# A two-block graph network kernel: source table in tiles of 128 rows by 512 columns, row stores and table stores split into two pieces

## The chip, the cores and the metric

The kernel runs as one program on one core of one Trainium2 chip. The core has TensorE (PE, matmuls, with a separate record for weight loads, PEld), VectorE (DVE), ScalarE (ACT), GpSimd (POOL) and SyncE (SP, which here does nothing but wait and issue DMAs), and 16 DMA engines that all of its transfers share. The metric is device microseconds of one launch, from the first instruction to the last. Three runs of the kernel before gave a median of 3380.68 us (3373.27 to 3386.21).

## The reference

The graph has 50,000 nodes with 128 features and 50,000 edges, sorted by destination. An attention block comes first, then a three-layer mean-aggregation block, each with a residual and a layer norm around it:

```python
h_src_e = (x @ W_src).reshape(N, 8, 16)[src]
e = leaky_relu(h_src_e + (x @ W_dst).reshape(N, 8, 16)[dst], 0.2)
s = einsum('ehd,hd->eh', e, attn)                 # softmax over the edges of one dst
out = segment_sum(h_src_e * alpha, dst) @ W_out + b_out + x
x = layernorm(x + layernorm(out) * gamma + beta)
x0 = x
for l in range(3):
    m = relu(concat([x[dst], x[src]]) @ psi_w[l] + psi_b[l])
    agg = segment_sum(m, dst) / max(deg, 1)
    x = relu(concat([x, agg]) @ phi_w[l] + phi_b[l]) + x
x = layernorm(x0 + x @ dp_w + dp_b)
```

## The kernel before

All numbers are fp32. The program has five stages, one after the other, with a semaphore (`phase_done`) between them: every engine waits for it before it goes on, and SP raises it only when the stage's last stores have landed.

**Table stage.** `hs_table = x @ W_src` is written to HBM, row by row, so that later stages can gather rows by `src`. The work goes in 100 tiles of 500 nodes: SP loads `xt_in` (128 feature partitions by 500 columns of the transposed `x`), PE makes four products of 125 nodes each into one PSUM bank (eight matmul instructions in the trace), ACT copies the bank to `hs_out` (125 partitions by 4 by 128), SP stores `hs_out` as 500 rows of 512 bytes. There are three buffers for `xt_in`, three for `hs_out`, two banks. SP's turn is: wait until the matmuls of tile i-3 are done, load tile i, wait for ACT's copy of tile i-3, store tile i-3 (lines 452 to 457). Beside it DVE and POOL cut the sorted edges into 500 blocks of at most 128 edges and make tables of them (`masks`, `dloc_r`). After the last tile SP stores these (lines 289 and 290, 125 partitions each) and waits for them (line 291); PE turns some of them.

**Attention stage.** 125 batches of 400 nodes and four edge blocks, as a software pipeline over 17 lags. POOL gathers source rows (`frows_b`, line 957, four indirect DMAs per batch); PE, ACT and DVE do the rest. Per batch SP loads `fx_b` and `fdl_b`, at every fourth batch `fmask_b` (line 932, which waits until DVE's scan `seg_sum` of the group before is done), and stores `xT_0` (line 938, 128 partitions), `y_table_0` out of `fy_b` (line 941) and `resid_rows` out of `fres_b` (line 943). The last two are row stores: 100 partitions by 4 rows by 128. `fy_b` and `fres_b` have four buffers each, so ACT's copy into `fy_b` (line 1044) and DVE's sum into `fres_b` (line 1118) wait for the store of four batches ago. PE reuses the banks that these two read (line 986 and line 995).

**Three layers**, each of 125 batches. POOL gathers rows of `y_table` (line 1385, four per batch); SP loads `xt_b` and `dl_b` and stores `xT` and the next `y_table` (line 1456; 100 partitions, six buffers). The last layer stores the output instead and also loads `x_b` (line 1449) from `resid_rows`, 100 partitions.

The loops are made by `walk`: it writes the first turns out, runs a hardware loop over whole turns (6 or 16 batches each) and writes the rest out as straight code.

Of the kernel before, what the change touches and what calls it, by code (L numbers as in the profile page):

```python
# [29 lines left out]
N = 50000  # L30
E = 50000
D = 128
# [5 lines left out]
BATCHES = N // BN  # L38
# [4 lines left out]
CP = BN // CT  # L43
BS = K * SLOTS
# [5 lines left out]
TP, TT = 125, 4  # L50
TN = TP * TT
TILES = N // TN
# [3 lines left out]
GP = BATCHES  # L56
GG = K
EC = E // TP
# [39 lines left out]
def walk(eng, body, count, lag, reach=2, pause=None, meanwhile=None, unroll=UNROLL):  # L98

    first = -(-(lag + reach) // unroll)
    for off in range(first * unroll):
        body(At(0, off, count, unroll))
    turns = count // unroll
    for start, end in ((first, turns),) if pause is None else ((first, pause), (pause, turns)):
        if start == pause:
            meanwhile()
        with eng.Fori(start, end) as turn:
            for off in range(unroll):  # L110
                body(At(turn, off, count, unroll))
    for off in range(count % unroll + lag):
        body(At(0, turns * unroll + off, count, unroll))
# [8 lines left out]
def gnn_kernel(nc, xT, x, dst_heads, dst_raw, edge_cuts, src_flat, dst_pad, w_src, w_dst, attn, w_out, b_out, gamma, beta, norm_cols,  # L122
               psi_dst, psi_src, psi_b, phi_x, phi_agg, phi_b, dp_w, dp_b, out):
    ctx = ExitStack()
    with ctx:
# [18 lines left out]
        hs_table = dram("hs_table", [N, D])  # L144
        attT = dram("attT", [D, N])
        resid_rows = dram("resid_rows", [N, D])
        xT_l = [dram(f"xT_{l}", [D, N]) for l in range(LAYERS)]
        y_table = [dram(f"y_table_{l}", [N, D]) for l in range(LAYERS)]
# [138 lines left out]
        def tables_sync(sp):  # L287
            sp.wait_ge(tables_ready, 1)
            sp.dma_start(masks_d.rearrange("(p g) m s -> p (g m s)", g=GG), masks[:].rearrange("p g m s -> p (g m s)")).then_inc(tables_out, 16)
            sp.dma_start(dloc_d.rearrange("(p g) s -> p (g s)", g=GG), dloc_r[:].rearrange("p g s -> p (g s)")).then_inc(tables_out, 16)  # L290
            sp.wait_ge(tables_out, 32)
# [209 lines left out]
        e_src = sb("e_src", [TP, 1], I32)  # L501
        e_ints = sb("e_ints", [TP, 3], I32)
        e_row_i = sb("e_row_i", [TP, 2, TP], I32)
        e_cols = sb("e_cols", [TP, 3])
        e_row = sb("e_row", [TP, 2, TP])
        e_more = sb("e_more", [TP, 1])
        e_put_f = sb("e_put_f", [TP, 1])
        e_put = sb("e_put", [TP, 1], I32)
        is_last = sb("is_last", [TP, 1])
        same = sb("same", [TP, TP])  # L510
        carry_on = sb("carry_on", [TP, TP])
        src_rows = sb("src_rows", [TP, D])
        dst_rows = sb("dst_rows", [TP, D])
        max_rows = sb("max_rows", [TP, H])
        e_pre = sb("e_pre", [TP, D])
        e_leaky = sb("e_leaky", [TP, D])
        e_prod = sb("e_prod", [TP, D])
        e_score = sb("e_score", [TP, H])
        e_keep = sb("e_keep", [H, TP])
        e_pen = sb("e_pen", [H, TP])  # L520
        e_sT = sb("e_sT", [H, TP])
        e_run = sb("e_run", [H, TP])
        e_last = sb("e_last", [H, 1])
        e_shift = sb("e_shift", [TP, H])
        e_max = sb("e_max", [TP, H])
        e_terms = sb("e_terms", [TP, D + H])
        e_total = sb("e_total", [TP, D + H])
        e_den = sb("e_den", [TP, H])
        e_inv = sb("e_inv", [TP, H])
        e_out = sb("e_out", [TP, D])  # L530
# [30 lines left out]
        hd_table = dram("hd_table", [N, D])  # L561
        max_table = dram("max_table", [N, H])
        score_d = dram("score_d", [E, H])
        att_rows = dram("att_rows", [N, D])
        agrows_in = dram("agrows_in", [N, D])
        aggT_d = dram("aggT_d", [D, N])
        fin_rows = dram("fin_rows", [N, D])
        xT_last = dram("xT_last", [D, N])
# [120 lines left out]
        def edge_sync(sp, after, kind, **_):  # L689
            with sp.Fori(0, EC) as t:  # L690
                sp.dma_start(e_src[:], src_flat[bass.ds(t * TP, TP), :]).then_inc(e_loaded, 16)
                sp.dma_start(e_ints[:, 0:1], dst_pad[bass.ds(t * TP + 1, TP), :]).then_inc(e_loaded, 16)
                sp.dma_start(e_ints[:, 1:2], dst_pad[bass.ds(t * TP + 2, TP), :]).then_inc(e_loaded, 16)
                sp.dma_start(e_ints[:, 2:3].unsqueeze(1), dst_pad[bass.ds(t * TP, 1), :].rearrange("a b -> (a b)").partition_broadcast(TP)).then_inc(e_loaded, 16)
                for r in range(2):
                    sp.dma_start(e_row_i[:, r, :].unsqueeze(1), dst_pad[bass.ds(t * TP + (1 - r), TP), :].rearrange("a b -> (a b)").partition_broadcast(TP)
                                 ).then_inc(e_loaded, 16)
                if kind == "attend":
                    sp.dma_start(e_score[:], score_d[bass.ds(t * TP, TP), :]).then_inc(e_loaded, 16)
                if kind == "scores":  # L700
                    sp.wait_ge(e_scored, after(e_scored, t, 1))
                    sp.dma_start(score_d[bass.ds(t * TP, TP), :], e_score[:]).then_inc(e_kept, 16)
# [19 lines left out]
        def edge_tensor(pe, after, kind, **_):  # L722
            w = D + H if kind == "attend" else D + 1
            with pe.Fori(0, EC) as t:
                if kind == "scores":
                    pe.wait_ge(e_scored, after(e_scored, t, 1))
                    apart(pe)
                    nc.tensor.transpose(bank[0][0:H, 0:TP], e_score[:], ident[0:TP, 0:TP]).then_inc(e_turned, 1)
                    pe.wait_ge(e_ran, after(e_ran, t, 1))
                    apart(pe)  # L730
                    nc.tensor.transpose(bank[1][0:TP, 0:H], e_run[:], ident[0:H, 0:H]).then_inc(e_turned, 1)
                else:

                    pe.wait_ge(e_terms_in, after(e_terms_in, t, 1))
                    nc.tensor.matmul(bank[0][0:TP, 0:w], same[:], e_terms[:, 0:w], start=True, stop=False)
# [1011 lines left out]
```

## Time and profile before

| what | value |
|---|---|
| median of three runs | 3380.68 us |
| the profiled execution | 3367.01 us, span of its instructions 3365.2 us |
| busy share of the span | PE 91%, DVE 71%, POOL 60%, ACT 53% |
| DMA | 660 MB, 196 GB/s over the span |
| table stage, first load to its last table landed | 13.5 to 337.0 us |
| attention stage | 338 to 1383 us |
| layers 0, 1 and 2 | 1384 to 2035, 2036 to 2687, 2688 to 3365 us |

The shares are averages over stages that have different limits, so each stage has to be read by itself. The granted clock is that of TensorE as a share of full speed; the DMA share is the mean over the 16 DMA engines.

### The profile page before, as it was taken

How to read it: one execution, taken by the hardware profiler on the slowest of the kernel's cores; microseconds unless marked ns; L12 is line 12 of the kernel's file. 1: busy time of each engine (PE TensorE's matmuls, PEld its weight loads, DVE VectorE, ACT ScalarE, POOL GpSimd, SP SyncE). 2: the span in 40 equal slices, each digit the busy share in tenths (PEclk: the TensorE clock that was granted, in tenths of full speed). 3: DMA queues.
4: the chain of work that ended last, by engine and by line, in shares of the span. 5: the costliest groups of instructions: out<-in, count | busy, mean ns of one | idle time of the engine just before them, and what ended most of it. 6: DMA issues, size and time to landing. Idle time of an engine off the chain costs nothing.

```text
span 3365.2 us, 74835 instructions
## 1 busy us (share of the span) xinstructions
PE 3062.3 (91%) x20161; PEld 2577.8 (77%) x20161; DVE 2405.2 (71%) x6311; ACT 1795.0 (53%) x3665; POOL 2014.8 (60%) x2013
## 2 busy tenths in 40 slices
PE   5665799999999999799999998999999899999998
PEld 4554577777777777688888887888888788888886
DVE  7000698888888888566666665666666589999998
ACT  1111477777777777344444443444444356666666
POOL 0000776555555540477777776777777677777775
PEclk6555799999999999899999999999999999999999
DMA  5554566655656554588878776777887778887776
GB/s 162 172 171 151 158 181 180 192 164 174 189 153 194 170 168 131 164 224 225 225 222 225 222 217 189 224 222 224 226 222 225 195 202 225 222 216 216 217 214 174
DMA packets 643913, 660.03 MB, mean 196 GB/s; under 512 B 65318, under 2 KB 543335, under 8 KB 643645
## 3 DMA queue, kind: packets, MB, share of 16 engines
q1 hardware_dynamic: 579034, 526.45, 52.1%
q0 software_dynamic: 64736, 132.11, 17.5%
q8 instruction: 37, 0.61, 0.1%
q14 instruction: 106, 0.87, 0.1%
HBM read 426.61 MB, written 231.68 MB: 196 GB/s over the span
## 4 chain that ended last, share of the span: by engine, by line
POOL 42%; PE 19%; issue 18%; SPq 9%; DMA 6%; DVE 4%; ACT 1%; POOLq 1%; DVEq 0%; ACTq 0%
POOL rows_b L1385 41%; SPq L453 6%; PE bank L995 3%; DMA resid_rows<-fres_b 3%; PE bank L1001 2%; PE bank L1005 2%; PE bank L1011 2%; PE bank L986 2%; PE bank L1026 2%; PE bank L975 2%; PE bank L980 2%; PE bank L976 2%; SPq L457 1%; PE bank L1022 1%; POOL frows_b L957 1%
## 5 line engine op out<-in xcount | busy, mean ns | idle before, releaser
L1385 POOL DMA_INDIRECT rows_b<-y_table,idx_b x1500 | 1468.0, 979 | 618.9 <-issue 448.1
L957 POOL DMA_INDIRECT frows_b<-hs_table,fidx_b x500 | 539.4, 1079 | 669.8 <-DVE fidx_b L1097 293.9
L1591 DVE TENSOR_TENSOR pre_b<-bank,rows_b 128x512 f32<-128x512 f32 x375 | 257.7, 687 | 331.2 <-issue 237.4
L1488 PE MATMUL bank<-z_b,to_slot 128*128 128x128 f32 x3000 | 411.9, 281 | 57.5 <-DVE pre_b L1591 56.5
L1480 PE MATMUL bank<-psi_dst_s,xt_b 128*128 128x128 f32 x3000 | 404.7, 279 | 32.7 <-DMA xt_b<-xT 15.3
L1488 PEld LDWEIGHTS bank<-z_b,to_slot 128*128 128x128 f32 x3000 | 367.2, 193 | 75.8 <-issue 65.1
L1585 DVE TENSOR_SCALAR to_node<-iota_row,dloc_c,invdeg_c 128x128 f32<-128x128 f32 x1500 | 422.6, 366 | 0.0
L1541 ACT COPY agg_b<-bank 128x400 f32<-128x400 f32 x375 | 181.8, 485 | 420.6 <-PE bank L1496 420.6
L1496 PE MATMUL bank<-to_node,m_b 128*128 128x128 f32 x3000 | 397.7, 276 | 3.4 <-ACT m_b L1549 3.4
L1480 PEld LDWEIGHTS bank<-psi_dst_s,xt_b 128*128 128x128 f32 x3000 | 371.9, 195 | 35.0 <-issue 29.2
L1549 ACT ACTIVATE m_b<-pre_b 128x512 f32<-128x512 f32 x375 | 235.2, 627 | 299.4 <-DVE pre_b L1591 297.8
L1545 ACT ACTIVATE relu_b<-bank,phi_b_col 128x400 f32<-128x400 f32 x375 | 222.5, 593 | 280.3 <-PE bank L1504 280.3
L1496 PEld LDWEIGHTS bank<-to_node,m_b 128*128 128x128 f32 x3000 | 366.0, 193 | 4.1 <-ACT m_b L1549 4.1
L1503 PE MATMUL bank<-xt_b,phi_x_s 128*128 128x400 f32 x750 | 314.7, 501 | 0.0
L1504 PE MATMUL bank<-agg_b,phi_agg_s 128*128 128x400 f32 x750 | 313.2, 499 | 0.0
L1512 PEld LDWEIGHTS bank<-psi_src_s,xnew_b 128*100 128x100 f32 x2000 | 247.2, 167 | 79.2 <-issue 41.8
L470 PE MATMUL bank<-w_src_s,xt_in 128*125 128x128 f32 x800 | 203.2, 434 | 113.2 <-DMA xt_in<-in_xT 56.8
L1610 DVE TENSOR_TENSOR xnew_b<-relu_b,xt_b 128x400 f32<-128x400 f32 x375 | 215.8, 575 | 117.1 <-ACT relu_b L1545 116.7
L470 PEld LDWEIGHTS bank<-w_src_s,xt_in 128*125 128x125 f32 x800 | 174.7, 322 | 141.6 <-ACT hs_out L481 93.7
L1574 DVE TENSOR_TENSOR z_b<-bank,psi_b_bc 128x512 f32<-128x512 f32 x375 | 255.4, 681 | 9.8 <-PE bank L1480 5.3
L1512 PE MATMUL bank<-psi_src_s,xnew_b 128*100 128x128 f32 x2000 | 259.5, 273 | 0.8 <-DVE xnew_b L1610 0.8
L1504 PEld LDWEIGHTS bank<-agg_b,phi_agg_s 128*128 128x128 f32 x750 | 142.9, 191 | 108.9 <-issue 0.2
(158 smaller groups left out, 5213.6 us busy)
## 6 DMA issues: line engine op xcount, KB each, us to landing
dl_b<-dloc_d SPq DMA_DIRECT2D x375, 256.0 KB
xt_b<-xT SPq DMA_DIRECT2D x375, 200.0 KB
xT<-xnew_b SPq DMA_DIRECT2D x250, 200.0 KB
y_table<-yrow_b SPq DMA_DIRECT2D x250, 200.0 KB
fdl_b<-dloc_d SPq DMA_DIRECT2D x125, 256.0 KB, 5.2
xt_in<-in_xT SPq DMA_DIRECT2D x100, 250.0 KB, 6.3
hs_table<-hs_out SPq DMA_DIRECT2D x100, 250.0 KB
fx_b<-in_xT SPq DMA_DIRECT2D x125, 200.0 KB, 5.8
```

The costliest lines, as they stand in the source:

```text
L470: last = nc.tensor.matmul(bank[i.slot(2)][0:TP, t * D:(t + 1) * D], xt_in[:, i.slot(3), t * TP:(t + 1) * TP], w_src_s[:], start=True, stop ...
L957: nc.gpsimd.indirect_dma_start(frows_b[:, i.slot(AHEAD), k, :], None, hs_table, bass.IndirectOffsetOnAxis(ap=fidx_b[:, i.slot(AHEAD), k:k ...
L1385: nc.gpsimd.indirect_dma_start(rows_b[:, i.slot(UNROLL), k, :], None, table, bass.IndirectOffsetOnAxis(ap=idx_b[:, i.slot(UNROLL), k:k + 1 ...
L1480: last = nc.tensor.matmul(wide[0][:, b * D:(b + 1) * D], xt_b[:, i.slot(UNROLL), FROM[b]:FROM[b] + WIN], psi_dst_s[:, l, :], start=True, s ...
L1488: last = nc.tensor.matmul(wide[1][:, b * D:(b + 1) * D], to_slot[:, j.slot(2), b * SLOTS:(b + 1) * SLOTS], z_b[:, j.slot(2), b * D:(b + 1) ...
L1496: last = nc.tensor.matmul(bank[0][:, FROM[b]:FROM[b] + WIN], m_b[:, k.slot(2), b * D:(b + 1) * D], to_node[:, k.slot(2), b, :], start=b == ...
L1503: nc.tensor.matmul(bank[1][:, 0:BN], phi_x_s[:, l, :], xt_b[:, q.slot(UNROLL), :], start=True, stop=False)
L1504: nc.tensor.matmul(bank[1][:, 0:BN], phi_agg_s[:, l, :], agg_b[:, q.slot(2), :], start=False, stop=True).then_inc(g_q, 1)
L1512: last = nc.tensor.matmul(bank[2 + y.slot(2)][0:CP, c * D:(c + 1) * D], xnew_b[:, y.slot(UNROLL), c * CP:(c + 1) * CP], last_w, start=True ...
L1574: v.tensor_tensor(z_b[:, i.slot(2), :].rearrange("p (k d) -> p k d", k=K), wide[0][:, 0:BS].rearrange("p (k d) -> p k d", k=K), psi_b_bc[: ...
L1585: last = v.tensor_scalar(to_node[:, j.slot(2), b, :], iota_row[:], dloc_c[:, bass.ds(j.n(0, K) + b, 1)], invdeg_c[:, bass.ds(j.n(0, K) + b ...
L1591: v.tensor_tensor(pre_b[:, j.slot(2), :], wide[1][:, 0:K * D], rows_b[:, j.slot(UNROLL), :, :].rearrange("p k d -> p (k d)"), ALU.add).the ...
```

## The change

Four things change together. The table stage works on tiles of 128 nodes by 4, so on 512 columns: 98 tiles, with the node count padded to `NP` = 50,176 in the input, the output and the tables in HBM (a row of a transposed table is 200,704 bytes long instead of 200,000). The stores of 100 partitions, and the load of `x_b`, become two DMAs, of 96 partitions and of 4, and the waits for them count both. The stores of `masks` and `dloc_r` become two each, of 112 partitions and of 13. And DVE's loops in the attention stage and in the layers run one turn less, whose batches are written out behind the loop. The path for other graphs, which these inputs do not take, is renamed along (`EP`).

```diff
-TP, TT = 125, 4
+TP, TT = 128, 4
 TN = TP * TT
-TILES = N // TN
+TILES = -(-N // TN)
+NP = TILES * TN
+PARTS = ((0, 96), (96, CP))
+TABLE_PARTS = ((0, 112), (112, GP))
...
-def walk(eng, body, count, lag, reach=2, pause=None, meanwhile=None, unroll=UNROLL):
+def walk(eng, body, count, lag, reach=2, pause=None, meanwhile=None, unroll=UNROLL, short=0):
...
-    turns = count // unroll
+    turns = count // unroll - short
...
-    for off in range(count % unroll + lag):
+    for off in range(count - turns * unroll + lag):
         body(At(0, turns * unroll + off, count, unroll))
...
-        hs_table = dram("hs_table", [N, D])
+        hs_table = dram("hs_table", [NP, D])
...
-            sp.dma_start(masks_d.rearrange("(p g) m s -> p (g m s)", g=GG), masks[:].rearrange("p g m s -> p (g m s)")).then_inc(tables_out, 16)
...
+            for lo, hi in TABLE_PARTS:
+                sp.dma_start(masks_d.rearrange("(p g) m s -> p (g m s)", g=GG)[lo:hi, :],
+                             masks[lo:hi, :, :, :].rearrange("p g m s -> p (g m s)")).then_inc(tables_out, 16)
...
-                    sp.dma_start(node_rows(resid_rows, d), fres_b[:, d.slot(4), :, :]).then_inc(h_res_out[d.slot(4)], 16)
+                    for lo, hi in PARTS:
+                        sp.dma_start(node_rows(resid_rows, d)[lo:hi, :, :], fres_b[lo:hi, d.slot(4), :, :]).then_inc(h_res_out[d.slot(4)], 16)
...
-                    wait(act, h_y_out[d.slot(4)], d.use(4) * 16)
+                    wait(act, h_y_out[d.slot(4)], d.use(4) * 16 * len(PARTS))
...
-            walk(dve, body, BATCHES, 13, reach=4, unroll=AHEAD)
+            walk(dve, body, BATCHES, 13, reach=4, unroll=AHEAD, short=1)
```

SP at the end of the table stage, before: four tiles written out behind the loop, of 500 columns and 125 partitions.

```order
L453 DMA xt_in<-in_xT 128x500
L457 DMA hs_table<-hs_out 125x4x128
L453 DMA xt_in<-in_xT 128x500
L457 DMA hs_table<-hs_out 125x4x128
L453 DMA xt_in<-in_xT 128x500
```

The same place now, with the table stores behind it.

```order
L461 DMA xt_in<-in_xT 128x512
L465 DMA hs_table<-hs_out 128x4x128
L461 DMA xt_in<-in_xT 128x512
L465 DMA hs_table<-hs_out 128x4x128 x4
L295 DMA masks_d<-masks 112x2048
L297 DMA dloc_d<-dloc_r 112x512
L295 DMA masks_d<-masks 13x2048
L297 DMA dloc_d<-dloc_r 13x512
```

The order of loads and stores on SP's queue stays; the tiles are fewer and wider, and each table goes out in two DMAs.

SP in the attention stage, one batch of it before, from the mask load on:

```order
L932 DMA fmask_b<-masks_d 128x1x512
L938 DMA xT<-x1T_b 128x400
L941 DMA y_table<-fy_b 100x4x128
L943 DMA resid_rows<-fres_b 100x4x128
L923 DMA fx_b<-in_xT 128x400
L925 DMA fdl_b<-dloc_d 128x512
```

And now:

```order
L941 DMA fmask_b<-masks_d 128x1x512
L947 DMA xT<-x1T_b 128x400
L951 DMA y_table<-fy_b 96x4x128
L951 DMA y_table<-fy_b 4x4x128
L954 DMA resid_rows<-fres_b 96x4x128
L954 DMA resid_rows<-fres_b 4x4x128
L931 DMA fx_b<-in_xT 128x400
L933 DMA fdl_b<-dloc_d 128x512
```

Nothing is moved past anything else, but two more DMAs stand between the mask load and the next batch's loads, and the store of `resid_rows` stands behind one more.

## Rows read from the trace of the kernel before

**Rows 1.** Windows by stage: us, busy of each engine, clock, DMA share, GB/s

```profile
25.00:306.00 281.00, 190.26 (x742) 162.88 (x742) 45.56 (x76) 54.41 (x93) 4.85 (x4) 0.51 0.58 172
306.00:345.00 39.00, 14.47 (x56) 11.41 (x56) 3.88 (x14) 4.16 (x7) 4.67 (x5) 0.50 0.41 130
390.00:1300.00 910.00, 871.99 (x5316) 689.41 (x5314) 782.31 (x1450) 688.34 (x1306) 500.37 (x461) 0.99 0.60 173
1400.00:2660.00 1260.00, 1216.75 (x8809) 1058.78 (x8808) 836.20 (x2199) 521.41 (x978) 945.51 (x977) 0.99 0.78 220
2710.00:3340.00 630.00, 608.89 (x4360) 527.02 (x4359) 603.91 (x2284) 422.94 (x1075) 483.13 (x482) 1.00 0.80 216
```

**Rows 2.** Line 453, the table stage's loads: duration of the issue on SP

```profile
L453 SPq DMA_DIRECT2D xt_in<-in_xT x100: 328/2286/3122, 13.5 to 307.9; - x100
DMA to landing us min/median/max: 2.7/6.3/7.2
```

**Rows 3.** Waits within 25 to 306 us: us in total, times, longest

```profile
ACT hs_out L481 <- DMA hs_table<-hs_out: 226.6, 93, 3.7
```

**Rows 4.** Timeline of one tile of the table stage: start, us, what

```profile
149.41 2.31 SPq L453 DMA_DIRECT2D xt_in<-in_xT  x1
149.87 2.07 PE L470 MATMUL bank<-w_src_s,xt_in 128*125 128x128 f32 x8 [0.99 <-ACT hs_out L481]
151.94 0.30 SPq L457 DMA_DIRECT2D hs_table<-hs_out  x1
152.20 0.58 ACT L481 COPY hs_out<-bank 125x512 f32<-125x512 f32 x1 [2.41 <-DMA hs_table<-hs_out]
```

**Rows 5.** Chain that ended last, at the end of the table stage

```profile
307.90 2.43 SPq L453
...
310.38 6.48 DMA hs_table<-hs_out
...
317.55 6.39 DMA hs_table<-hs_out
...
324.27 12.72 DMA dloc_d<-dloc_r
```

**Rows 6.** The page's DMA issues: count, KB each, median us to landing

```profile
fdl_b<-dloc_d SPq DMA_DIRECT2D x125, 256.0 KB, 5.2
psi_dst_s<-in_psi_dst SPq DMA_DIRECT2D x3, 64.0 KB, 2.2
```

**Rows 7.** Chain that ended last, around one mask load of the attention stage

```profile
747.07 0.59 SPq L932
...
748.59 0.33 SPq L941
...
749.02 4.93 DMA resid_rows<-fres_b
...
754.05 0.70 DVE fres_b L1118
```

**Rows 8.** Waits within 390 to 1300 us

```profile
PE bank L986 <- ACT fy_b L1044: 17.7, 23, 1.6
PE bank L995 <- DVE fres_b L1118: 17.4, 20, 2.2
DVE fmsg_b L1106 <- issue: 14.9, 4, 4.0
PEld bank L986 <- ACT fy_b L1044: 7.8, 5, 1.9
```

**Rows 9.** The page's groups of POOL: count, busy, mean ns, idle before

```profile
L1385 POOL DMA_INDIRECT rows_b<-y_table,idx_b x1500 | 1468.0, 979 | 618.9 <-issue 448.1
L957 POOL DMA_INDIRECT frows_b<-hs_table,fidx_b x500 | 539.4, 1079 | 669.8 <-DVE fidx_b L1097 293.9
```

**Rows 10.** Line 1385, duration of one gather in ns

```profile
L1385 POOL DMA_INDIRECT rows_b<-y_table,idx_b x1500: 938/944/1752, 1384.0 to 3340.3; - x188
```

**Rows 11.** Waits of SP's own queue, whole span

```profile
SPq L1456 <- ACT yrow_b L1553: 691.6, 246, 5.5
```

More of the change, by code:

```diff
@@ L141, in dram @@
             return nc.dram_tensor(name, shape, dt, kind="Internal").ap()
-        hs_table = dram("hs_table", [N, D])
[L145 to L148, printed above, removed]
+        hs_table = dram("hs_table", [NP, D])
+        attT = dram("attT", [D, NP])
+        resid_rows = dram("resid_rows", [NP, D])
+        xT_l = [dram(f"xT_{l}", [D, NP]) for l in range(LAYERS)]
+        y_table = [dram(f"y_table_{l}", [NP, D]) for l in range(LAYERS)]
         masks_d = dram("masks_d", [NBLK, 4, SLOTS])
@@ new lines, in gnn_kernel @@
+        e_put_f = sb("e_put_f", [EP, 1])
+        e_put = sb("e_put", [EP, 1], I32)
+        is_last = sb("is_last", [EP, 1])
+        same = sb("same", [EP, EP])
+        carry_on = sb("carry_on", [EP, EP])
+        src_rows = sb("src_rows", [EP, D])
+        dst_rows = sb("dst_rows", [EP, D])
+        max_rows = sb("max_rows", [EP, H])
+        e_pre = sb("e_pre", [EP, D])
+        e_leaky = sb("e_leaky", [EP, D])
+        e_prod = sb("e_prod", [EP, D])
+        e_score = sb("e_score", [EP, H])
@@ L1116, in body @@
                     dve.wait_ge(h_turned, d.n(1))
[L1117 removed]
+                    wait(dve, h_res_out[d.slot(4)], d.use(4) * 16 * len(PARTS))
                     v.tensor_tensor(fres_b[:, d.slot(4), :, :], row_p[0:CP, :].rearrange("p (c d) -> p c d", d=D),
@@ L1455, in body @@
                     sp.wait_ge(g_yev, k.n(base + 1))
-                    sp.dma_start(block_rows(out if last_layer else y_table[l + 1], k), yrow_b[:, k.slot(UNROLL), :, :]
-                                 ).then_inc(g_yo[k.slot(UNROLL)], 16)
+                    for lo, hi in PARTS:
+                        sp.dma_start(block_rows(out if last_layer else y_table[l + 1], k)[lo:hi, :, :], yrow_b[lo:hi, k.slot(UNROLL), :, :]
+                                     ).then_inc(g_yo[k.slot(UNROLL)], 16)
             walk(sp, body, BATCHES, lag)
             for s in range(UNROLL):
-                sp.wait_ge(g_yo[s], 16 * uses(UNROLL, l + 1)[s])
+                sp.wait_ge(g_yo[s], 16 * len(PARTS) * uses(UNROLL, l + 1)[s])
                 sp.wait_ge(cols_out[s], 16 * uses(UNROLL, min(l + 1, LAYERS - 1))[s])
@@ L1532, in body @@
                     act.wait_ge(f_sh, g.n(1))
-                    wait(act, g_yo[g.slot(UNROLL)], (g.use(UNROLL) + turns[g.slot(UNROLL)]) * 16)
+                    wait(act, g_yo[g.slot(UNROLL)], (g.use(UNROLL) + turns[g.slot(UNROLL)]) * 16 * len(PARTS))
                     for c in range(CT):
```

146 lines of the change are left out of this document (70 added, 76 removed).

## The prediction, written before the change was run

> **What bounds the kernel now.** The first view to read is the table of windows by stage [rows 1], because the limits differ. In the attention stage PE is busy for 872.0 of 910 us at a granted clock of 0.99: PE bounds it, and only its idle 4% can be won. In the layers POOL's gathers take 979 ns each [rows 9], and between two of them it idles with nothing to wait for, 448.1 us over 1500 gathers, so 0.3 us each. Four of these make 5.1 us per batch and 125 batches 640 us, which is a layer. POOL bounds the layers; PE, at 97%, stands just behind it.
>
> The table stage has no such engine. PE is busy for two thirds of the time at a clock of 0.51, the lower of the two levels, ACT for a fifth, and the DMA engines show a mean share of only 0.58 [rows 1]. But SP, which only issues, is stuck in its issues: a load's issue takes 0.33 us at best and 2.29 us at the median, and the load lands after 6.3 us where the fastest took 2.7 [rows 2]. ACT waits 226.6 us, 2.4 us per tile, for the store that holds its buffer [rows 3], and PE waits for ACT [rows 4]. A transfer queue that backs up while the mean share is 0.58 means that a few of the 16 engines are full and the others idle. In the layers, by contrast, the share is 0.78 at 220 GB/s [rows 1]. So the table stage is bound by the few engines that its 125-partition stores use. From the load at 13.5 us to that at 307.9 us [rows 2] there are 99 steps: 294.4 us, 2.97 us each.
>
> The Trainium skill, DMA: Bandwidth & Descriptors, section "Why a DMA increments its semaphore by 16 and not by 1", says that a DMA issued from SP runs on the largest number of engines, up to 16, that divides the slowest dimension of both sides. By it 125 partitions get 5 engines, 100 get 10, and 96, 112 and 128 get 16. An estimate by that page: a full engine now carries 50.0 + 15.6 KB per tile and would carry 32 KB, so 2.97 us would become 1.45 us, if nothing else set the pace. The rows below say that other things do.
>
> **Table stage.** A tile is now 256 KB in and 256 KB out, spread evenly. Three floors for its time T:
> - DMA. At 172 GB/s for a share of 0.58, and 220 GB/s for 0.78 [rows 1], full engines would move 297 and 282 GB/s; 524 KB then take 1.77 to 1.86 us.
> - PE. Eight matmul instructions take 2.07 us at the lower clock [rows 4]. If PE were granted the higher level this would be far less.
> - The cycle of the three load buffers: 3T is an issue, a landing, eight matmuls and some 0.25 us of semaphores. A 64 KB load on an empty chip lands in 2.2 us [rows 6]; that is about 1.8 us fixed. At 17.6 GB/s per engine (282 over 16) a 16 KB share takes 0.93 us, and there is up to one store's share ahead of it: 2.7 to 3.7 us. With 3.7 us, 3T = 0.35 + 3.7 + 2.07 + 0.25 = 6.4 us, T = 2.12 us.
>
> I take 2.15 us. The bounds are 1.86 us (DMA alone, PE at the higher level) and 2.6 us (a landing of 5.2 us, as the 256 KB load `fdl_b` shows among the attention stage's bursts [rows 6]). 98 tiles have 97 steps: 208.6 us instead of 294.4, **-86 us** (-114 to -42).
>
> **End of the table stage.** From the last load at 307.90 us the chain runs through one store's landing of 6.48 us, a second of 6.39 and the table stores, whose last lands at 336.99 us [rows 5]: 29.1 us. Now an issue, a landing of 3 us, matmuls and copy of 2.7 us, a store's landing of 3 us, and 1.25 MB of tables at 282 GB/s plus 2 us, 6.4 us instead of 12.7: together 15.5 us. **-14 us** (-18 to -6, the last if only the table stores shrink).
>
> **Attention stage.** At every fourth batch SP stands behind DVE's scan and then sends, in a row, mask, `xT_0`, `y_table_0` and `resid_rows`; the last lands 4.93 us after its issue at 749.02, and DVE's next `fres_b` had waited for it until 754.05 [rows 7]. PE loses 17.4 us behind `fres_b` and 17.7 + 7.8 us behind `fy_b` [rows 8]: 43 us is all that faster landings can bring. The pieces change two things. From 747.07, the queue holds mask, `xT_0`, `y` and `resid`. I assume that a row store sits on ten engines, since 100 partitions share out evenly over ten and not over 16. One of these then carries 256/16 + 200/16 + 200/10 + 200/10 = 68.5 KB; with 96 partitions spread over all 16 it is 52.5 KB, plus 4 KB on a few for the small pieces. The burst needs 6.9 us to 753.95, 1.8 of it fixed, so 5.1 us for 68.5 KB or 74 ns per KB, and 12 to 16 KB less is 0.9 to 1.2 us earlier. Against it, one more issue stands ahead of `resid` and one more in it; one store follows the next by 0.43 us (748.59 to 749.02 [rows 7]), so 0.4 to 0.9 us later. Between a gain of 0.8 and nothing I take 0.4 us less per group of four batches, at 30 groups **-12 us**. Bounds: all stalls gone, -43 us; or landings as slow as now behind both issues, 0.9 us more at each group, +27 us.
>
> SP has room for two more issues per batch: in the layers it waits 691.6 us in 246 batches, 2.8 of 5.1 us, for ACT's `yrow_b` alone [rows 11], and a piece costs 0.43 us. The work that hides it is POOL's gathers; with 0.43 us added and none hidden the layers would lose 375 x 0.43 = 161 us, but an idle queue of 2.8 us excludes that.
>
> **DVE's shorter loop.** Four times in the attention stage DVE stands 3.7 us (14.9 in all) before `fmsg_b` with nothing to wait for [rows 8]; these four lie 16 batches apart, where the loop turns back. One turn less is one return less. PE has slack for part of it: **-2 us** (-4 to 0).
>
> **Layers.** POOL's work is the same, so I put them at **-2 us**, 0.5 us for each of four stage ends whose last row store lands on more engines. The bounds: if POOL's mean of 979 ns came down to its median of 944 [rows 9, 10], 1500 x 35 ns = -52 us; if it went half way to the 1079 ns of the attention stage, +75 us. Nothing in the change touches a gather, so I keep neither but widen the range a little.
>
> **Sum.** -86 - 14 - 12 - 2 - 2 = -116 us on the profiled execution's 3367.0 us (a span of 3365.2 us and 1.8 us around it): 3251 us. The runs' median, 3380.7 us, is 13.7 us above that execution, so the same sum gives 3265 us there.
>
> **The rivals.**
> 1. *Even better.* PE gets the higher clock in the table stage, T falls to the DMA floor, and most of PE's 43 us of stalls goes: -114 - 18 - 35 - 4 = -171 us, 3210 us. For it: the attention stage and the layers are granted 0.99 [rows 1], and a new stage may be too. Against it: this stage and its end show 0.51 and 0.50 [rows 1], and PE would still pause in each tile.
> 2. *The table stage stays slow.* The loads' landing stays near 5 to 6 us because all engines now carry both streams, T is 2.6 us or more: -20 to -50 us, about 3340 us. For it: the attention stage's 128-partition load takes 5.2 us at a share of only 0.60 [rows 1, 6]. Against it: that load queues behind a burst.
> 3. *Splitting brings nothing.* The two pieces land no sooner than the whole, and each row store costs its second issue: attention +27 us in place of -12, the rest as forecast, -77 us, 3304 us. For it: 0.43 us per issue stands in the chain itself [rows 7]. Against it: the burst there lasts 6.9 us for some 70 KB on an engine, so bytes count. The Trainium skill, DMA: Bandwidth & Descriptors, section "Rules for kernel authors", says of two transfers to disjoint partition halves that they serialize on the same engines and that one should not bother. It supposes a whole transfer that already uses all 16.
> 4. *Slower.* The transposed tables get rows of 200,704 bytes, 49 x 4096, so that all 128 rows of a load lie at one offset within 4 KB. If memory served these worse, `xT` loads and stores, 400 of some 1112 KB per batch of a layer, would take longer. At twice their time the share of 0.78 becomes 0.78 x 1.36 = 1.06: the DMA engines bound the layers, 640 us becomes about 680 in each, and with the table stage's loads slower too the whole is near 3400 us. It decides from about 1.8 times on. No row of the trace shows this stride, so nothing here speaks for it or against it.
>
> **How the numbers follow.** Forecast 0.65, rival 1 0.12, rival 2 0.11, rival 3 0.07, rival 4 0.05. The predicted time is the forecast's 3265 us. Rival 1 is the low end, 3210 us; the high end, 3330 us, takes in rival 3 and the faster half of rival 2. Some 0.5% (17 us) is what a measurement of this kernel tells from no change. Faster by more: forecast, rivals 1 and 3, and most of rival 2, 0.91. Within: the rest of rival 2, 0.04. Slower: rival 4, 0.05.
>
> **What would show it.** In the profile after, SP's load issues in the table stage should be short, most near 0.4 us, the loads land in 3 to 4 us, the steps be 2.0 to 2.3 us with PE or the loads ending last, and ACT's wait for `hs_table` nearly gone. The table stores should land in about 6 us. In the attention stage PE's waits behind `fy_b` and `fres_b` should be smaller than 43 us, and the layers keep 5.1 us per batch with POOL at 979 ns. I am wrong if the load issues stay long, if PE's stalls grow, or if a layer's length moves by more than 10 us.

## The result, and the profile after

The changed kernel's median is 3226.82 us (3212.49 to 3237.51 in four runs), that of the kernel before on the same chip 3383.44 us: -156.6 us, a ratio of 0.9537 with a 95% interval of 0.9492 to 0.9582. The forecast was -116 us, the range held the time, and the measured time lies nearer to rival 1 (3210 us) than to the forecast (3265 us).

The profiled execution took 3237.51 us, the slowest of its four, with a span of 3235.7 us. That of before, at 3367.01 us, lay 16 us below its median. So the two profiles lie only 129.5 us apart, and the 27 us between -129.5 and -156.6 cannot be given to a stage. With each stage taken from its first gather to the next one's, the 129.5 us are:

| stage | before | after | difference | forecast |
|---|---|---|---|---|
| table stage, to the first attention gather | 339.1 | 205.3 | -133.8 | -100 |
| attention stage, to the first layer's gather | 1044.9 | 1019.9 | -25.0 | -14 |
| layer 0 | 652.6 | 653.8 | +1.2 | |
| layer 1 | 652.1 | 655.7 | +3.6 | -2 for all three |
| layer 2 | 676.5 | 701.0 | +24.5 | |

Two stages gave more than forecast, and layer 2 gave back 24.5 us that stood in no term of the forecast. First the windows by stage of the kernel after; columns as in [rows 1].

```profile
25.00:190.00 165.00, 109.50 (x738) 92.87 (x737) 45.29 (x76) 54.24 (x93) 4.86 (x4) 0.97 1.01 297
255.00:1170.00 915.00, 894.72 (x5470) 705.90 (x5469) 806.42 (x1493) 709.92 (x1349) 511.23 (x462) 0.99 0.62 177
1240.00:1870.00 630.00, 613.28 (x4450) 533.05 (x4449) 418.92 (x1109) 267.17 (x496) 474.66 (x489) 1.00 0.78 220
2560.00:3210.00 650.00, 612.21 (x4306) 521.78 (x4305) 597.09 (x2266) 420.39 (x1069) 504.05 (x479) 1.00 0.76 208
```

Against [rows 1] the table stage has turned over: the DMA share went from 0.58 to 1.01, the rate from 172 to 297 GB/s, and TensorE's granted clock from 0.51 to 0.97, from the lower level to the higher. In the attention stage PE's busy share rose from 95.8% to 97.8%. The first layer is as before. In the last layer POOL is busier (504 us for 479 gathers, where it was 483 us for 482), and it moves 208 GB/s instead of 216.

The loads of the table stage (duration of the issue in ns, least, median and most), which answer [rows 2]:

```profile
L461 SPq DMA_DIRECT2D xt_in<-in_xT x98: 328/338/686, 13.5 to 189.5; - x98
```

and one of its tiles in the timeline (start, us, what), which answers [rows 4]:

```profile
100.04 0.34 SPq L461 DMA_DIRECT2D xt_in<-in_xT  x1
100.44 1.15 PE L478 MATMUL bank<-w_src_s,xt_in 128*128 128x128 f32 x8 [0.57 <-DMA xt_in<-in_xT]
100.68 0.40 SPq L465 DMA_DIRECT2D hs_table<-hs_out  x1
101.63 0.59 ACT L489 COPY hs_out<-bank 128x512 f32<-128x512 f32 x1 [1.14 <-PE bank L478]
101.88 0.34 SPq L461 DMA_DIRECT2D xt_in<-in_xT  x1
```

The issue fell from 2286 to 338 ns. Now PE waits for a load and ACT for PE; ACT's 226.6 us behind the stores [rows 3] are gone from the list of waits. From 13.5 to 189.5 us there are 97 steps of 1.81 us, where there were 99 of 2.97.

The trace holds each DMA packet, a piece of a transfer, with its start and duration. A count of the packets in flight at each moment finds exactly five for 30% of the time before the change (100 to 300 us), never fewer than five for any time to speak of, and five or six for 51%. After it (50 to 180 us) the most frequent count is 16, and it is 14 to 18 for 81% of the time.

The chain that ended last, at the end of the table stage:

```profile
189.55 3.41 DMA xt_in<-in_xT
...
194.81 2.29 DMA hs_table<-hs_out
...
199.71 3.46 DMA dloc_d<-dloc_r
```

From the last load to the last table landed it is 13.6 us, against 29.1 us [rows 5]: the last store's landing takes 2.29 us instead of 6.39 and the last table's 3.46 instead of 12.72, and in place of another store's landing (6.48 us) the chain holds the last load's (3.41 us).

The waits of the attention stage, 255 to 1170 us (total, times, longest), which answer [rows 8]:

```profile
DVE fmsg_b L1117 <- issue: 10.3, 3, 3.6
PE bank L997 <- ACT fy_b L1055: 9.4, 22, 1.0
PE bank L1006 <- DVE fres_b L1129: 7.8, 7, 2.4
PEld bank L997 <- ACT fy_b L1055: 6.4, 5, 1.7
```

PE's 42.9 us behind the two row stores have become 23.6. The chain around one mask load shows how, beside [rows 7]:

```profile
575.13 0.61 SPq L941
...
576.55 0.35 SPq L951
...
577.08 3.28 DMA y_table<-fy_b
...
580.44 0.59 ACT fy_b L1055
```

In [rows 7] the chain ran over the store of `resid_rows`, and DVE's sum began 6.98 us after the mask load's issue. Here it runs over the `y` store, and ACT's copy begins 5.31 us after that issue. These are two different stores. Compared store by store, over all waits of the stage for them and counted from the mask load's issue, the `resid_rows` store lands after 6.05 us at the median, before after 6.96, and the `y` store after 5.15 us, before after 5.52. The `resid_rows` store is issued 0.58 us later than before, since one more issue stands ahead of it, and still lands 0.9 us earlier.

The page's groups of gathers, against [rows 9]:

```profile
L1396 POOL DMA_INDIRECT rows_b<-y_table,idx_b x1500 | 1499.5, 1000 | 617.1 <-issue 452.7
L968 POOL DMA_INDIRECT frows_b<-hs_table,fidx_b x500 | 549.4, 1099 | 501.4 <-DVE fpre_b L1174 212.3
```

The layers' gather takes 1000 ns instead of 979, which over 1500 is 31 us; its idle time is the same. By layer it is 972, 976 and 1051 ns, where it was 967, 968 and 1001. The last layer's 50 ns over 500 gathers are the 24.5 us of the table above. A stretch of the timeline there shows what slow gathers have in common:

```profile
2801.64 0.48 DVE L1404 TENSOR_SCALAR to_slot<-dl_b,iota_col 128x512 f32<-128x512 f32 x1
2801.65 1.28 POOL L1396 DMA_INDIRECT rows_b<-y_table,idx_b  x1 [0.30 <-issue]
...
2803.24 0.94 POOL L1396 DMA_INDIRECT rows_b<-y_table,idx_b  x1 [0.31 <-issue]
...
2806.99 1.79 POOL L1396 DMA_INDIRECT rows_b<-y_table,idx_b  x1 [0.30 <-issue]
2807.48 0.48 DVE L1404 TENSOR_SCALAR to_slot<-dl_b,iota_col 128x512 f32<-128x512 f32 x1
```

A gather that runs beside `to_slot`, DVE's compare of 512 columns, takes 1.28 or 1.79 us, the others 0.94. Of the layer's 500 gathers 108 take more than 1.15 us; in 72% of these DVE was at `to_slot` 0.2 us after the start, in none of those under 1.0 us. The 125 gathers that overlap `to_slot` at any point average 1.34 us, the other 375 average 0.96. Before the change DVE was at `to_slot` 0.2 us after the start of 12 gathers of this layer; now it is for 80.

### The profile page after: what moved, and what is told of

The parts are those of the page before. It is cut to its first block, busy times and chain, and to the rows that moved or that the text cites. A ratio compares the mean times of both kernels' runs of the same rounds, so it can differ in the third digit from the quotient of the medians.

```text
span 3235.7 us, 76403 instructions
## 1 busy us (share of the span) xinstructions
PE 2983.1 (92%) x20145; PEld 2500.3 (77%) x20145; DVE 2395.5 (74%) x6311; ACT 1801.6 (56%) x3663; POOL 2056.3 (64%) x2013
## 4 chain that ended last, share of the span: by engine, by line
POOL 44%; PE 23%; issue 18%; DMA 7%; DVE 3%; SPq 2%; ACT 1%; POOLq 1%; DVEq 0%; ACTq 0%
POOL rows_b L1396 44%; DMA xt_in<-in_xT 4%; PE bank L1006 3%; PE bank L997 3%; PE bank L1012 2%; PE bank L1016 2%; PE bank L1022 2%; PE bank L1037 2%; DMA y_table<-fy_b 2%; PE bank L986 2%; PE bank L987 2%; PE bank L991 2%; PE bank L478 1%; PE bank L1033 1%; POOL frows_b L968 1%
## 5 line engine op out<-in xcount | busy, mean ns | idle before, releaser
L1396 POOL DMA_INDIRECT rows_b<-y_table,idx_b x1500 | 1499.5, 1000 | 617.1 <-issue 452.7
L968 POOL DMA_INDIRECT frows_b<-hs_table,fidx_b x500 | 549.4, 1099 | 501.4 <-DVE fpre_b L1174 212.3
L1404 DVE TENSOR_SCALAR to_slot<-dl_b,iota_col 128x512 f32<-128x512 f32 x375 | 190.3, 507 | 22.4 <-DMA dl_b<-dloc_d 22.2
L1548 ACT ACTIVATE yrow_b<-fsum,fshift,frstd 100x128 f32<-100x128 f32 x500 | 204.2, 479 | 0.0
```

The source lines that it names most:

```text
L968: nc.gpsimd.indirect_dma_start(frows_b[:, i.slot(AHEAD), k, :], None, hs_table, bass.IndirectOffsetOnAxis(ap=fidx_b[:, i.slot(AHEAD), k:k ...
L1396: nc.gpsimd.indirect_dma_start(rows_b[:, i.slot(UNROLL), k, :], None, table, bass.IndirectOffsetOnAxis(ap=idx_b[:, i.slot(UNROLL), k:k + 1 ...
```

## The experiments

Two questions were open: which part of the change gave what, and above all whether the engines that a store uses are the cause; and why the last layer grew. In the expectations a letter means the theory that is named there. The first three kernels make one part of the change alone, the fourth keeps the old tiles and splits their stores, and the others start from the full change. A ratio is to the kernel before on the same chip. The stages of the profiled executions, in us, cut as in the table above:

| kernel | ratio, 95% interval | table | attention | layer 0 | layer 1 | layer 2 |
|---|---|---|---|---|---|---|
| e1_tile | 0.9634 (0.9618 to 0.9651) | 213.6 | 1050.7 | 651.5 | 653.5 | 690.3 |
| e2_rows | 0.9965 (0.9950 to 0.9980) | 339.3 | 1021.1 | 654.6 | 652.4 | 698.2 |
| e3_short | 0.9985 (0.9963 to 1.0006) | 338.7 | 1048.8 | 652.2 | 654.7 | 683.4 |
| e4_store112 | 0.9635 (0.9619 to 0.9652) | 213.6 | 1054.0 | 651.1 | 653.1 | 680.1 |
| e5_six | 0.9535 (0.9499 to 0.9570) | 197.6 | 1013.4 | 654.2 | 654.5 | 701.0 |
| e6_mask_last | 0.9547 (0.9520 to 0.9574) | 204.1 | 1008.5 | 653.7 | 652.0 | 695.7 |
| e8_tt | 0.9608 (0.9550 to 0.9665) | 204.9 | 1015.7 | 675.1 | 674.0 | 672.3 |
| e9_last_whole | 0.9508 (0.9479 to 0.9537) | 205.3 | 1017.0 | 654.7 | 656.1 | 673.5 |
| e10_act_slot | 0.9404 (0.9388 to 0.9420) | 204.5 | 1015.3 | 647.5 | 648.6 | 662.5 |
| e11_three | 0.9450 (0.9434 to 0.9466) | 198.0 | 1004.0 | 654.4 | 653.8 | 683.9 |
| e12_three_act | 0.9378 (0.9362 to 0.9395) | 193.3 | 1007.4 | 645.9 | 651.0 | 666.5 |
| e13_split_act | 0.9361 (0.9345 to 0.9376) | 199.5 | 1006.0 | 647.4 | 648.3 | 662.2 |

**Tiles of 128 by 512 alone.** The edit is shown against the full change.

```diff
-PARTS = ((0, 96), (96, CP))
+PARTS = ((0, CP),)
...
-TABLE_PARTS = ((0, 112), (112, GP))
+TABLE_PARTS = ((0, GP),)
...
-            walk(dve, body, BATCHES, 13, reach=4, unroll=AHEAD, short=1)
+            walk(dve, body, BATCHES, 13, reach=4, unroll=AHEAD, short=0)
...
```

> The changed kernel with only its tiles of 128 by 512; row stores whole (100 partitions), table stores whole (125), DVE's loops as before. Theory A (the table stage was bound by the few engines under its 125-partition stores, and everything else in that stage follows from them): the stage from first to last load takes 176 us as in the full change instead of 294, the whole is 118 to 128 us faster than before, and the attention stage keeps its 1047 us. Theory B (the gain needs the other parts too): less than 100 us.

The table stage's loads took 176 us as in the full change, and the attention stage 1050.7 us, as long as before. What the loads gained comes from the tiles alone. The end of the stage is 8 us longer than in the full change (213.6 against 205.3 us), which is what the split table stores give.

**Row stores in 96 and 4 alone.** The tiles stay at 125, the table stores whole, DVE's loops as before. The edit is shown against the kernel before; the other row stores and the load of `x_b` are split likewise.

```diff
-sp.dma_start(node_rows(y_table[0], d), fy_b[:, d.slot(4), :, :])
+for lo, hi in ((0, 96), (96, CP)):
+    sp.dma_start(node_rows(y_table[0], d)[lo:hi, :, :], fy_b[lo:hi, d.slot(4), :, :])
...
```

> The kernel before with only the row stores, and the last layer's load, split at 96 partitions. Theory A (fewer bytes on the fullest engines let the burst behind the mask load land earlier): attention stage 15 to 25 us shorter than 1047 us, PE's waits behind fy_b and fres_b down from 43 us to some 24. Rival (a second issue costs what the landing gains, and the 25 us of the full change come from elsewhere): attention stage within 8 us of before or longer. The layers: unchanged by theory A; if the last layer's 24 us loss in the full change is the pieces' doing, it shows here too.

The attention stage shrank by 23.8 us, and the same waits as in [rows 8] shrank with it, now 26.9 us (390 to 1300 us):

```profile
PE bank L1006 <- DVE fres_b L1129: 9.9, 8, 2.5
PE bank L997 <- ACT fy_b L1055: 9.7, 21, 1.2
PEld bank L997 <- ACT fy_b L1055: 7.3, 5, 1.9
```

So the split accounts for nearly the whole gain of the attention stage, 23.8 of 25.0 us. In the same kernel the last layer grew by 21.7 us, and most of the gain was gone again: 0.35% is left over the whole kernel.

**DVE's loops one turn shorter alone.**

```diff
-walk(dve, body, BATCHES, 13, reach=4, unroll=AHEAD)
+walk(dve, body, BATCHES, 13, reach=4, unroll=AHEAD, short=1)
...
```

> The kernel before with only DVE's loops one turn shorter. Theory A: one return of the loop less in the attention stage, 2 to 4 us; the layers are bound by GpSimd's gathers and do not move; the whole is within 0.3% of before. Rival: the 25 us of the attention stage, or part of the last layer's change, come from here: 10 us or more.

One of the four returns is gone (12.5 us in 3 waits before `fmsg_b`, where there were 14.9 in 4), but the attention stage took 1048.8 us, 3.9 us more than before, and the ratio's interval includes 1. No gain is seen.

**Old tiles, their stores split at 112.** This tells the engines from everything else that the wider tile brings: 500 columns, 125 partitions, and 100 tiles stay. Row stores are whole, the table stores split as in the change.

```diff
-sp.dma_start(rows_of(hs_table, k), hs_out[:, k.slot(3), :, :]).then_inc(t_out[k.slot(3)], 16)
+for lo, hi in ((0, 112), (112, TP)):
+    sp.dma_start(rows_of(hs_table, k)[lo:hi, :, :], hs_out[lo:hi, k.slot(3), :, :]).then_inc(t_out[k.slot(3)], 16)
```

> The kernel before with tiles of 125 by 500 as they were, but the store of hs_table split into 112 and 13 partitions, and the table stores too. Theory A (engines): a step of the table stage falls from 2.97 us to about 1.9 to 2.1 us (one more issue of 0.4 us per tile on SP, 3 partitions fewer per product), so the stage is 85 to 105 us shorter and the table stores land some 8 us earlier. Theory B (the width of 512 columns, rows of 2048 bytes at aligned places, padded tables): the step stays above 2.7 us.

Its loads, and its window of the table stage from 25 to 175 us:

```profile
L461 SPq DMA_DIRECT2D xt_in<-in_xT x100: 328/373/517, 13.5 to 197.5; - x100
```

```profile
25.00:175.00 150.00, 95.12 (x649) 80.23 (x648) 45.49 (x76) 47.40 (x81) 4.85 (x4) 0.97 1.00 281
```

99 steps of 1.86 us, a DMA share of 1.00, the clock at 0.97: the split alone does nearly all of it. Neither 512 columns nor the padding is needed. Nor is it the second DMA by itself, since the full change and e1_tile store a tile in one. The Trainium skill, DMA: Bandwidth & Descriptors, section "Why a DMA increments its semaphore by 16 and not by 1", says that a DMA runs on the largest number of engines, up to 16, that divides the slowest dimension of both sides; by it 125 partitions get 5 and 112 get 16. The trace agrees: the same bytes go from a share of 0.58 to 1.00 when only the partition count of the stores changes, and the packets in flight, exactly five for 30% of the time before, are 14 to 18 for 81% of it here too. The 1.45 us that followed from that page was too low, since the share reaches 1.00 at 1.86 us here and at 1.81 us in the full change.

**Six buffers for `xt_in`**, on top of the full change, to see whether the load cycle or the DMA engines set the 1.81 us.

```diff
-xt_in = sb("xt_in", [D, 3, TN])
+xt_in = sb("xt_in", [D, 6, TN])
...
-wait(sp, t_mm, i.n(-2))
+wait(sp, t_mm, i.n(-5))
```

> The full change with six buffers for the loads of the table stage instead of three. Theory A (after the change the stage is bound by the DMA engines: their share reads 1.01 and a step takes 1.81 us): the step stays within 1.75 to 1.85 us and the loads only land later, after 5 us or more instead of 3.8. Rival (the cycle of three buffers, issue plus landing plus matmuls, sets the step): the step falls to 1.5 us or less, 25 us off the stage.

```profile
L464 SPq DMA_DIRECT2D xt_in<-in_xT x98: 337/376/1058, 13.6 to 181.3; - x98
```

97 steps of 1.73 us, at 310 GB/s and a share of 1.00 from 25 to 175 us. The step fell by only 0.08 us, and the rival's 1.5 us did not come. But theory A's other sign is missing as well: the loads land after 3.9 us at the median, where 5 us or more was expected. They did not run ahead as the edit meant them to. SP's queue is in order, and a store that waits for ACT's copy stands between two loads (SP's waits from 25 to 175 us):

```profile
SPq L468 <- ACT hs_out L492: 30.5, 48, 2.1
```

So this run does not tell whether the DMA engines or this order on SP hold the step at 1.73 us. The kernels e11 to e13, with the same code in this stage, took 1.72, 1.68 and 1.75 us a step, at up to 319 GB/s.

**The mask load behind the row stores**, on top of the full change: SP's `fmask_b` load moves from ahead of `xT_0` to behind the stores of `resid_rows`.

```diff
-                late = i
-                if late.opens(Q):
...
                         sp.dma_start(node_rows(resid_rows, d)[lo:hi, :, :], fres_b[lo:hi, d.slot(4), :, :]).then_inc(h_res_out[d.slot(4)], 16)
+                late = i
+                if late.opens(Q):
```

> The full change with the mask load, and its wait for DVE's scan, moved on SP's queue behind the batch's row stores. Theory A (what PE still waits for behind fy_b and fres_b in the attention stage, some 32 us, is the stores' place behind that wait, not their landing): these waits go, the stage falls from 1020 us to 985 to 1000. Rival (landing time itself is too long for four buffers): they stay above 20 us and the stage stays within 8 us.

The attention stage took 1008.5 us: 11.4 us less, where 20 to 35 were expected. ACT and DVE wait for neither store any more. What is left of PE's waits (19.4 us, 255 to 1170 us) has another cause, which was not traced:

```profile
PE bank L1006 <- DVE fres_b L1129: 8.4, 4, 3.0
PEld bank L997 <- ACT fy_b L1055: 6.8, 4, 2.3
PE bank L997 <- ACT fy_b L1055: 4.2, 4, 1.7
```

They come four times each, with up to 3.0 us. The median did not show the gain (0.9547 against 0.9537).

**`to_slot` as a tensor_tensor**, on top of the full change.

```diff
-nc.vector.tensor_scalar(to_slot[:, i.slot(2), :], dl_b[:, i.slot(3), :], iota_col[:, 0:1], None,
-                        ALU.is_equal).then_inc(made, 1)
+nc.vector.tensor_tensor(to_slot[:, i.slot(2), :], dl_b[:, i.slot(3), :], iota_col[:, 0:1].broadcast_to([WIN, BS]),
+                        ALU.is_equal).then_inc(made, 1)
```

> The full change with the layers' to_slot compare written as a tensor-tensor operation (the column broadcast) instead of a tensor-scalar one; same result. In the trace of the full change 71% of the last layer's gathers that took over 1.15 us, and none of those under 1.0, had to_slot running 0.2 us after their start. Theory A (a gather that is being issued is held up while this operation runs): gathers average 0.95 to 0.96 us in all layers, the last layer falls from 701 us to 650 to 670, the other two by 5 to 10 us each, although to_slot itself gets 0.2 us longer. Rival (the split stores and loads of the last layer slow its gathers): the gathers' mean there stays above 1.02 us and the layer at 695 us or more.

It takes longer itself:

```profile
L1404 DVE TENSOR_TENSOR to_slot<-dl_b,iota_col x375: 674/685/819, 1229.2 to 3213.2; 128x512 f32<-128x512 f32 x188
```

against 480 ns at the median in the full change. Layer 2 fell to 672.3 us, but layers 0 and 1 rose to 675 and 674 us, with their gathers at 1015 and 1012 ns. Neither forecast came. The form of the compare is not the cause: in layer 0 a gather that overlaps the new form takes 1.08 us, and 0.98 elsewhere. In layer 2 the edit moved when the two meet: `to_slot` now starts within the first 0.4 us of 7 gathers, in the full change of 80.

**Whole stores and loads in the last layer**, on top of the full change. The load of `x_b` is `x1_b` in the code.

```diff
-                    for lo, hi in PARTS:
+                    for lo, hi in ((0, CP),):
                         sp.dma_start(x1_b[lo:hi, j.slot(3), :, :], block_rows(resid_rows, j)[lo:hi, :, :]).then_inc(g_x1[j.slot(3)], 16)
...
-for lo, hi in PARTS:
+for lo, hi in ((0, CP),) if last_layer else PARTS:
     sp.dma_start(block_rows(out if
...
```

> The full change with the last layer's output stores and residual loads whole again (100 partitions). Theory A (the last layer's 24 us come from how GpSimd's gathers happen to fall against DVE's to_slot; the pieces have at most an indirect hand in that): the layer takes anything between 675 and 700 us and its length follows the gathers' mean, 500 gathers times the change of the mean. Rival (the pieces cost it): it returns to 676 us, and the whole is 20 us faster than the full change.

Layer 2 took 673.5 us, its gathers 995 ns: 56 ns less each, over 500 gathers, are the whole of the 27.5 us. By itself this looks as if the pieces were the cause. But here `to_slot` starts within the first 0.4 us of only 12 gathers, so both theories still stand.

**`to_slot` on ScalarE**, on top of the full change, stores split as there.

```diff
...
+wait(act, g_slot1h, i.n(base))
+nc.scalar.activation(near_s[:], dl_b[:, i.slot(3), :], ACT.Square, bias=iota_col[:, 0:1], scale=-1.0).then_inc(h_near, 1)
...
+nc.scalar.activation(to_slot[:, i.slot(2), :], near_s[:], ACT.Relu, bias=one_col[:, 0:1], scale=-1.0).then_inc(g_slot1h, 1)
...
-slot_one_hot(dve, i, dl_in, g_u, g_slot1h, base, uses(3, l))
```

> The full change, but the layers' to_slot is made by ScalarE in two instructions (Square, then Relu, as the attention stage makes its own) and no longer by VectorE's is_equal. Theory A (a gather that begins while VectorE makes to_slot is held up until that instruction ends): no gather is met by it any more, so the mean falls from 0.97/0.98/1.05 us to 0.94 to 0.96 us in the three layers; layer 2 falls from 701 us to 650 to 675 us, layers 0 and 1 from 654 to 640 to 650 us, together 30 to 70 us less than the full change. Theory B (the gathers of layer 2 are slow because of what the DMA queues carry there, the split stores and loads of the last layer): the mean of layer 2 stays near 1.05 us and its length near 700 us. Against both: ScalarE is busy for some 440 us of layer 2 and gets about 180 us more; if it then sets the pace, the gathers are fast and the layer is not shorter.

Its group of gathers, and its window of the last layer:

```profile
L1396 POOL DMA_INDIRECT rows_b<-y_table,idx_b x1500 | 1446.4, 964 | 614.4 <-issue 451.5 <-DVE idx_b L1409 158.0 <-DVE idx_b L1414 4.6
```

```profile
2525.00:3150.00 625.00, 609.25 (x4385) 527.87 (x4384) 557.87 (x2163) 569.15 (x1315) 475.93 (x490) 1.00 0.83 220
```

The gathers take 959, 960 and 973 ns, and layer 2 662.5 us with split stores: 38.5 us less, which is 500 gathers by the 78 ns between 1051 and 973. One comparison takes the gathers in the same place: of those that start 0.4 to 0.7 us after DVE began `fsum`, behind which the full change ran `to_slot`, 77 average 1.345 us there, and 38 average 0.943 us here. ACT is now busy for 569 of 625 us and does not set the pace. The four runs lie within 3.7 us of each other, where those of the full change spread over 25 us.

**The three gains together**, to_slot on DVE:

> The full change with three edits that each gave something alone: six buffers for xt_in, the mask load behind the row stores, and the last layer's output stores and x_b loads whole. If their gains add up (5 to 8 us, 11 us and 28 us in the profiles) the profiled span is some 45 us below the full change's 3235.7 us: 3185 to 3195 us, and the ratio to the kernel before is 0.943 to 0.950. Theory A (the last layer's loss is a matter of when VectorE's to_slot falls against the gathers, which a change of what is stored only happens to move): layer 2 may come out anywhere from 672 to 701 us with the same stores. Theory B (it is the split stores themselves): layer 2 is 673 us again, as with whole stores alone.

This is the sum of the edits of e5, e6 and e9. It took 3194.1 us in the profile. Layer 2, with whole stores, is 683.9 us and not 673: the same stores give another length when what stands ahead of them is moved.

**All four, and the same with the last layer split.** The first is e11's kernel with e10's edit; the second leaves out e9's.

> All that gave something: six buffers for xt_in, the mask load behind the row stores, whole stores and loads in the last layer, and to_slot made by ScalarE. If it all adds up, the table stage ends at 198 us and the attention stage takes 1004 us as with the three edits, and the layers take 647, 649 and 662 us as with ScalarE's to_slot: 3160 us. Theory A (to_slot on VectorE holds gathers up; split or whole stores only move when they meet): layer 2 takes 660 to 665 us with whole stores here and with split ones in the other kernel, within 4 us of each other. Theory B (split stores themselves slow the gathers, or the queue): layer 2 is at least 10 us shorter here than in the kernel with split stores.

> The same but for the last layer, whose stores and loads are split as in the full change. Theory A: as long as the kernel with whole ones, within 4 us, layer 2 at 660 to 665 us, the gathers of the last layer at a mean of 0.96 to 0.98 us in both. Theory B: layer 2 at least 10 us longer than with whole ones, the gathers slower too.

Layer 2 takes 666.5 us with whole stores and 662.2 with split ones, and the gathers 977 and 973 ns. With `to_slot` off DVE the pieces cost nothing. The group of e13:

```profile
L1398 POOL DMA_INDIRECT rows_b<-y_table,idx_b x1500 | 1446.8, 965 | 613.9 <-issue 451.5 <-DVE idx_b L1411 157.4 <-DVE idx_b L1416 4.9
```

It is the fastest kernel here: 3162.43 us, 0.9361 (0.9345 to 0.9376) against 0.9537, by these ratios some 60 us less than the change.

## Why the prediction was right, and where it was not

**What bounds the table stage: right.** The stage was bound by the few engines of the 125-partition stores; e4 shows it by the partition count alone, e1 without a second DMA, and the five packets in flight fit five engines.

**The step of 2.15 us: wrong, 1.81 us.** Loads gave -118 us in place of -86, more than the lower bound of -114. The term that failed is PE's time in the load cycle. I took 2.07 us for the eight matmuls, since this stage had shown a clock of 0.51; it became 0.97 and the matmuls took 1.15 us. With that and the landing measured, 3.8 us at the median, my own formula gives 3T = 0.34 + 3.8 + 1.15 + 0.25 = 5.5 us, T = 1.85 us. The issue (0.34 us) and the landing (3 to 4 us) came as forecast. The chain that ended last shows this cycle at work, 5.1 to 5.4 us for each turn of three tiles:

```profile
63.72 3.73 DMA xt_in<-in_xT
...
67.50 1.17 PE bank L478 x8
...
68.82 3.93 DMA xt_in<-in_xT
```

So the table stage went as rival 1 had it. Six buffers took another 0.08 us off the step; what holds it then stays open. One figure did not follow from its own rows: 2.2 us less 64 KB at 282 GB/s leaves 2.0 us fixed and not 1.8, which would have put some 0.05 us on T.

**The end of the stage: right.** -15.5 us against -14, and the terms fit: a store's landing of 2.3 us for 3, and 6.1 us for the tables against 6.4.

**Attention stage: right in mechanism, too small.** -25 us in place of -12, inside the bounds. The term that was too small is the earlier landing in the burst: I set 0.9 to 1.2 us of it against 0.4 to 0.9 us of extra issues, and took 0.4 us net. The issue of the `resid_rows` store came 0.58 us later, as forecast, and the store still landed 0.9 us earlier, so some 1.5 us sooner after its issue. The measured gain is 0.8 us for each of 30 groups. Rival 3 is refuted by e2: there the store lands 5.90 us after the mask load's issue, against 6.96 before. The Trainium skill, DMA: Bandwidth & Descriptors, section "Rules for kernel authors", advises against two transfers to disjoint partition halves. Here, with stores of 100 partitions, the measurement decides for the split (23.8 us in e2).

**DVE's shorter loop: -2 us was not seen**, one return fewer or not.

**The layers: wrong.** "Nothing in the change touches a gather, so I keep neither" is the step that failed. Layers 0 and 1 moved by 1.2 and 3.6 us, and SP's extra issues are hidden there as forecast. Layer 2 grew by 24.5 us, beyond the 10 us that I had named as the sign of an error. The gather itself became slower, as it was not touched but met: DVE's `to_slot` now falls on the start of more gathers. Taking `to_slot` off DVE removes the loss with split stores (662.5 and 662.2 us) and with whole ones (666.5 us). With `to_slot` on DVE, layer 2 came out at 696 to 701 us when its stores were split and at 673 to 690 us when they were whole; the form e8 got 672 us with split ones. What sets these apart is how often the two meet. In the four kernels with split stores and the old form of `to_slot` on DVE it starts within the first 0.4 us of 67 to 80 gathers of layer 2, in the six with whole stores of 11 to 16, and such gathers average 1.35 to 1.49 us. So the pieces act by when `to_slot` runs, and not by what they carry. How they move that moment, and whether the output store or the load of `x_b` does it, was not tried.

The rows show gathers that take longer beside `to_slot` on DVE, and shorter ones when ScalarE makes it. The Trainium skill, SBUF — State Buffer, section "Who interferes with whom", says that VectorE and GpSimd share a pair of SBUF ports as an exclusive lock, that GpSimd is held off it when it wants to write a transfer's descriptors, and that ScalarE has ports of its own. It names tensor_scalar, the form of `to_slot`, among those that can take the pair for a whole instruction. The trace agrees in the pairs that it shows. Of tensor_tensor that section says that with both inputs in SBUF it contends with what GpSimd reads there, and infers that it leaves the writing of descriptors alone. In e8 gathers beside that form took 1.08 us against 0.98, so it does hold them up; whether in reading their indices or in writing descriptors no run here shows. That it is this lock, and why a gather that starts 0.5 us ahead of `to_slot` can lose 0.85 us (at 2806.99), was not measured. In e10 27 of the 500 gathers of layer 2 still exceed 1.15 us, and 70% of them have DVE at `xnew_b`, a sum of two SBUF tiles, 0.2 us after their start; so `to_slot` is not the only instruction that does it.

**Rival 4 (row pitch): nothing of it.** Layers 0 and 1 show 220 GB/s at a share of 0.78 and 218 at 0.77, before 221 and 219 at 0.78.

**Not settled.** The five stages explain -129.5 us of the profiles, the medians say -156.6. That -129.5 lies near the forecast's -116 is in part luck: the table stage gave 34 us more than forecast and the attention stage 11 us more, and the layers 31 us less. The spread of the full change's four runs, 25 us, is not explained either. It was 3.7 to 8.9 us in the three kernels with `to_slot` off DVE, but 7 to 9 us in e1, e4 and e11 too, where DVE makes it. Nor do these runs tell what raised the clock in the table stage: it is 0.97 with the old tiles too (e4), so the tile's shape is not it.

## What to carry to other kernels

When a queue's issues take microseconds and the mean DMA share is well below 1, look at the partition counts of the stores, and split off a piece so that the large one is a multiple of 16; a second small DMA is cheap where the issuing engine waits anyway (here it put the next store's issue 0.58 us later, and that store still landed 0.9 us earlier). The clock that a stage shows in the old profile is no constant of that stage: carry the prices at both levels in the sum. And a stage that is paced by gathers of GpSimd is not untouched by a change that only shifts when VectorE works: look at the slow gathers, not only at their mean, and see what VectorE does when they start.

## What the runs showed of the hardware that was not expected

- A gather of 128 rows takes 0.94 us undisturbed and up to 1.79 us when VectorE's compare of 512 columns runs beside it; with the compare on ScalarE the last layer took 662.5 us instead of 701.0.
- At a DMA share of 0.99 to 1.03 the rate was 281 GB/s with 125-partition tiles in two pieces, 297 with 128-partition ones and 305 to 319 with six load buffers, so a full share does not mean one rate.
- In the table stage before, whose stores have 125 partitions, exactly five DMA packets were in flight for 30% of the time; with stores of 128 or 112 partitions the most frequent count was 16.
- TensorE's granted clock in the table stage went from 0.51 to 0.97; in the tiles shown PE paused for 0.99 us [rows 4] before, and 0.57 us after.
